# A build-time list scheduler for an eight-core vision kernel gets new stage durations

## The chip, the cores and the metric

The program runs on all 8 cores of one Trainium2 chip. Each core computes 16 of the 128 images on its own; no core waits for another. The metric is the device time of the slowest core in microseconds (us), median of several runs, lower is better.

## The reference, cut to what matters

```python
def reference(x, cls_tok, conv_w, conv_b, W_proj, W_filt, Wg, W1, b1, W2, b2, ln_g, ln_b, out_g, out_b):
    # x: (128, 64, 64, 128) float32
    y = depthwise_conv3x3(x, conv_w) + conv_b          # padding 1
    h = mean_over_8x8_windows(y).reshape(128, 64, 128) # 64 tokens of 128 channels
    h = concat([broadcast(cls_tok), h], axis=1)        # 65 tokens
    # token mixing: three stages of causal FFT convolution with gates
    z = einsum('btw,wvs->btvs', layernorm(h), W_proj)  # s = 0..3
    y = z[..., 0]
    for i in range(3):
        y = irfft(rfft(y) * Ff[..., i]) * z[..., i + 1]
    h = h + y
    # feed-forward (FFN): 8 experts, 128 -> 512 -> 128, the best 2 weighted
    xn = layernorm(layernorm(h), ln_g, ln_b)
    o = gelu(xn @ W1[e] + b1[e]) @ W2[e] + b2[e]       # for all e
    conf = top-2 weights of softmax(xn @ Wg)
    return h + layernorm(layernorm(h) + sum_k conf_k * o[top_k], out_g, out_b)
```

## The kernel before

A core's 16 images are 8 tiles of two images (128 tokens each). A tile is loaded as 8 row loads of 512 KB (`load_x`), 4.2 MB in all, into one of three buffers of `xb`. The tiles form five groups of 1, 2, 2, 2 and 1 tiles (`GROUP_TILES`), numbered 0 to 4; tiles 1 and 2 are group 1, 3 and 4 are group 2, 5 and 6 are group 3, and 7 is group 4.

**What is done for a tile.** Convolution and pooling are reduced to window sums. Five adds of 128x1024 (`rows`, line 553) sum the rows of a window; the set `POOL_ROWS` says which of them run on POOL and which on DVE. Nine column adds (`cols`, line 595, POOL), three transposes (`stat_T`, line 767, PE) and three copies (`stat_copy`, ACT) follow. A buffer is free for a new tile when the tile's last `stat_T` is done.

**What is done for a group.** `conv`: 25 terms on DVE over the window sums (lines 1085 to 1090; each term one instruction over the group's tiles), dispatched in eight parts. `pool` (DVE, line 1143), `pool_T` (PE, line 775), `h0` (ACT), `stats0` (DVE, lines 989 to 1000), `std0` (POOL, line 565), `xp` (ACT). Then, three times per tile, `dft` (PE), `products` (DVE, lines 1157 and 1165), `idft` (PE), `y` (DVE, line 1170). Then `h1` (DVE), `std1` (POOL), `xhat` (ACT), `xhat_T` (PE), `xn` (ACT), `xn_lo` (DVE, line 1183). The FFN follows: for each expert two `ffn1` (PE) with a `gelu` (ACT) each, one `ffn2` per tile (PE), one `scale` (ACT) and one `add` (POOL, line 652). Beside it run `top2` and `confs` (DVE, to line 1041), `conf_T` (PE, line 822) and `bias` (PE). At the end `out_stats` (DVE), `out_std` (POOL), `out_norm` (ACT), `affine` (POOL, lines 575 to 581) and `store` (issued by ACT, line 975). Group 0 also needs the expert weights, 4 MB (`load_w`), which ACT and POOL split into two parts each (`split_hi`, `split_lo`, line 636).

**Order.** Each engine has one program and runs it strictly in order; waits between engines are semaphores. The order of the stages in the programs of PE, DVE, ACT and POOL is computed when the kernel is built. `stage_graph()` (line 105) lists every stage by `put(engine, ns, urgency, stage, g, k, after)`. `order_of_stages()` (line 274) simulates: of all stages whose predecessors are placed it takes the one with the smallest pair of (start time plus `PATIENCE` of its kind, urgency plus `SHIFT` of its kind). A start is the later of the engine's free time and the predecessors' ends, plus `HOP` = 280 ns when they are on another engine. So the earliest start decides, and the urgency only between equal starts. The durations `ns` are used for nothing else. Of the kinds in the stretches below, `rows` and `cols` have a patience of 300 ns, `conv` 600 and the mixing kinds none; `affine` has the shift -20.

**Loads.** SP's program is written out by hand, and so does not come from the scheduler: constants, tile 0, mixer constants, tiles 1 and 2, a wait for `stat_T` of tile 1, the weights (into the upper half of tile 1's buffer), tile 3, the first four rows of tile 4, then a wait for all of group 0's `ffn1` and for the 8 `split_hi` and 8 `split_lo` (line 533), then the other four rows of tile 4 and tiles 5 to 7, each after the `stat_T` of three tiles before. Rows are loaded in the order 0, 7, 1, 3, 2, 4, 5, 6; the first row add needs rows 1 and 3, so it needs the fourth load of its tile.

## Time and profile before

| what | us |
|---|---|
| median of 3 runs | 295.41 |
| lowest and highest run | 293.04, 297.46 |
| span of the profiled execution, slowest core (core 1) | 290.1 |
| spans of the 8 cores | 283.5 to 290.1 |
| busy: PE, DVE, POOL, ACT | 215.9, 187.0, 175.9, 118.5 |
| read from HBM, per core | 39.11 MB |

The profile is of one execution, and its rows tell of core 1 where no other core is named. Its total time is not listed apart; its span is 290.1 us, 2.9 below the lowest run and 5.3 below the median. A timeline row gives start, duration, engine, line, operation, names, and in brackets the idle time of the engine before the instruction with what ended it. Rows of equal kind in succession are merged (x8).

### The profile page before, as it was taken

To read this page: it belongs to the slowest core of one execution; us is meant where nothing else is said; L and a number is where in the kernel's file an instruction comes from. 1 tells how busy PE (TensorE), PEld (TensorE's weight loads), DVE (VectorE), ACT (ScalarE), POOL (GpSimd) and SP (SyncE) were. 2 spreads that over 40 slices of the span, in tenths; PEclk is the share of its full clock that TensorE was granted. 3 is DMA by queue.
4 is the path that set the end of the run, shared out by engine and by line. 5 is a ranking of instruction groups with operands and counts; after the bars stand their busy time and mean duration, and the time that the engine had idled before them with its cause. 6 is when DMAs were issued, how large, how long until landed. Compare 5 with 4: busy or idle time off the path is not lost.

```text
span 290.1 us, 4689 instructions; the slowest of 8 cores (283.5 to 290.1 us)
## 1 busy us (share of the span) xinstructions
PE 215.9 (74%) x1573; PEld 193.7 (67%) x1573; DVE 187.0 (64%) x518; ACT 118.5 (41%) x324; POOL 175.9 (61%) x210
## 2 busy tenths in 40 slices
PE   0587073866597879827899886875799999999990
PEld 0267071755496778617778885864689889989990
DVE  0216998479983599998948989999996333331000
ACT  0240011122566511134444446535515964576760
POOL 3269756977656697987897969935502451214423
PEclk9999665999759989975999999799999999999998
DMA  2999999999979976999999950000000000000000
GB/s 81 232 243 233 242 243 238 244 222 218 264 193 263 248 210 166 245 243 250 247 251 257 254 139 2 1 0 2 19 0 2 0 3 18 2 1 2 18 1 9
DMA packets 15384, 39.94 MB, mean 138 GB/s; under 512 B 2784, under 2 KB 4864, under 8 KB 15360
## 3 DMA queue, kind: packets, MB, share of 16 engines
q1 hardware_dynamic: 14144, 39.11, 55.7%
q10 hardware_dynamic: 1216, 0.53, 0.9%
q8 instruction: 12, 0.20, 0.3%
q14 instruction: 12, 0.10, 0.1%
HBM read 39.11 MB, written 0.53 MB: 137 GB/s over the span
## 4 chain that ended last, share of the span: by engine, by line
DVE 20%; PE 20%; SPq 18%; DMA 18%; POOL 9%; issue 6%; ACT 5%; ACTq 1%; POOLq 0%; DVEq 0%
PE bank L666 20%; DMA xb<-in_x 18%; DVE pooled L1090 11%; SPq L510 10%; POOL xb L595 3%; SPq L524 3%; ACT hid L837 3%; DVE xb L553 3%; POOL xb L553 2%; SPq L515 2%; SPq L525 2%; ACTq L975 1%; DVE prod L1165 1%; DVE prod L1157 1%; POOL ot L578 1%
## 5 line engine op out<-in xcount | busy, mean ns | idle before, releaser
L837 ACT ACTIVATE hid<-bank,b1s 128x256 f32<-128x256 f32 (+2 forms) x160 | 58.0, 433 | 53.9 <-PE bank L666 48.9
L1090 DVE SCALAR_TENSOR_TENSOR pooled<-stat,coef,pooled 128x252 f32<-128x252 f32 (+5 forms) x115 | 68.3, 654 | 0.0
L666 PE MATMUL bank<-w2s,hid 128*128 128x128 f32 x512 | 67.9, 282 | 0.2 <-ACT scaled L837 0.2
L666 PEld LDWEIGHTS bank<-w2s,hid 128*128 128x128 f32 x512 | 63.3, 197 | 1.7 <-issue 1.5
L595 POOL TENSOR_TENSOR xb<-xb 128x128 f32<-128x128 f32 (+1 forms) x72 | 53.6, 751 | 9.1 <-DMA xb<-in_x 3.9
L652 POOL TENSOR_TENSOR acc<-acc,scaled 128x256 f32<-128x256 f32 (+1 forms) x40 | 25.7, 643 | 48.3 <-ACT scaled L837 47.2
L553 POOL TENSOR_TENSOR xb<-xb 128x1024 f32<-128x1024 f32 x16 | 38.2, 2391 | 15.5 <-DMA xb<-in_x 8.5
L666 PE MATMUL bank<-xn_hi,w_hi 128*128 128x256 f32 (+1 forms) x128 | 40.5, 316 | 6.4 <-DVE xn_lo L1183 4.2
L553 DVE TENSOR_TENSOR xb<-xb 128x1024 f32<-128x1024 f32 x24 | 33.8, 1414 | 14.2 <-DMA xb<-in_x 13.9
L666 PE MATMUL bank<-xn_lo,w_hi 128*128 128x256 f32 (+1 forms) x128 | 37.1, 290 | 0.0
L666 PE MATMUL bank<-xn_hi,w_lo 128*128 128x256 f32 (+1 forms) x128 | 37.0, 289 | 0.0
L666 PEld LDWEIGHTS bank<-xn_hi,w_hi 128*128 128x128 f32 x128 | 25.9, 202 | 8.0 <-DVE xn_lo L1183 4.3
L837 ACT ACTIVATE stat<-bank 128x384 f32<-128x384 f32 x24 | 11.8, 492 | 37.2 <-PE bank L767 30.8
L666 PEld LDWEIGHTS bank<-xn_lo,w_hi 128*128 128x128 f32 x128 | 26.0, 203 | 0.0
L666 PEld LDWEIGHTS bank<-xn_hi,w_lo 128*128 128x128 f32 x128 | 25.8, 202 | 0.0
L837 ACT ACTIVATE scaled<-bank,conf 128x128 f32<-128x128 f32 x64 | 20.5, 382 | 9.8 <-PE bank L666 8.8
L666 PE MATMUL bank<-wc,ident_sb 128*128 128x128 f32 x180 | 24.1, 290 | 0.0
L666 PEld LDWEIGHTS bank<-wc,ident_sb 128*128 128x128 f32 x180 | 23.2, 208 | 0.0
L1165 DVE TENSOR_TENSOR prod<-prod 128x128 f32<-128x128 f32 x48 | 20.4, 466 | 0.8
L1157 DVE TENSOR_TENSOR prod<-bank,filt_re 128x256 f32<-128x256 f32 x24 | 10.1, 419 | 16.5 <-PE bank L666 16.5
L666 PE MATMUL bank<-prod,idft_sb 128*128 128x128 f32 x96 | 16.6, 292 | 5.2 <-DVE prod L1165 4.9
L767 PE MATMUL bank<-ident_sb,xb 128*128 128x128 f32 x72 | 14.2, 314 | 7.6 <-POOL xb L595 6.5
(129 smaller groups left out, 308.6 us busy)
## 6 DMA issues: line engine op xcount, KB each, us to landing
xb<-in_x SPq DMA_DIRECT2D x64, 512.0 KB, 20.6
xb<-in_w SPq DMA_DIRECT2D x8, 256.0 KB, 7.7
w2s<-in_w SPq DMA_DIRECT2D x8, 256.0 KB, 7.6
out_dram<-ot ACTq DMA_DIRECT2D x6, 64.0 KB, 2.2
hid<-in_w_proj SPq DMA_DIRECT2D x1, 256.0 KB, 5.4
hid<-in_pe_mats SPq DMA_DIRECT2D x1, 256.0 KB, 5.2
hid<-in_w_filt SPq DMA_DIRECT2D x1, 192.0 KB, 5.4
dft_sb<-in_dft SPq DMA_DIRECT2D x1, 128.0 KB, 15.6
```

The lines of the kernel that those rows point to most:

```text
L510: eng.dma_start(xb[:, t % XBUFS, r, :], row[t * IMG:(t + 1) * IMG, :, r].rearrange("b i j c -> (b i) j c"))\
L515: eng.dma_start(dst, src).then_inc(S["consts_loaded"], 16)
L524: eng.dma_start(w1_stage[:, e, :], w1[:, e, :]).then_inc(w1_loaded[e], 16)
L553: eng.tensor_tensor(xb[:, b, dst, :], xb[:, b, dst, :], xb[:, b, src, :], ALU.add).then_inc(row_sum[b][n], 1)
L595: eng.tensor_tensor(dst, dst, src, ALU.add).then_inc(S["col_sums"], 1)
L652: eng.tensor_tensor(acc[:, g % 2, 0:nt], acc[:, g % 2, 0:nt], scaled[:, k % 2, 0:nt, :], ALU.add)\
L666: return nc.tensor.matmul(o, lhsT, rhs, start=start, stop=stop)
L767: last = nc.tensor.transpose(bank[STAT_BANK][:, n * P:(n + 1) * P], xb[:, t % XBUFS, STAT_ROW[k], a:a + CH], ident[:, :])
L837: return nc.scalar.activation(o, i, f, **kw)
L1090: V.scalar_tensor_tensor(out=dst, in0=src, scalar=coef[:, a, b:b + 1], in1=dst, op0=ALU.mult, op1=ALU.add).then_inc(s, 1)
L1157: V.tensor_tensor(prod[:, 2 * m:2 * m + 2, t], CHAIN[t][:, 0:2 * CH].rearrange("p (z c) -> p z c", z=2), f[:, k, :].unsqueeze(1).to_broadc ...
L1165: V.tensor_tensor(prod[:, m, t], prod[:, m, t], prod[:, 3 - m, t], op)\
```

## The change

Nothing but the second argument of `put` is changed, for most stages. Loads, the text of each stage, `SHIFT`, `PATIENCE`, `POOL_ROWS` and `HOP` are the same. The core of the diff, with `nt` the tiles of the group:

```diff
-    put("DMA", 7500, 0, "load_consts")
+    put("DMA", 8300, 0, "load_consts")
...
-                put("DMA", 1460, 0, "load_w", 0, e, [("stat_T", STAGE_TILE, STAT_ORDER[-1])])
+                put("DMA", 1900, 0, "load_w", 0, e, [("stat_T", STAGE_TILE, STAT_ORDER[-1])])
...
-            put("DMA", 1460 if t or r != LOAD_ORDER[0] else 3000, 0, "load_x", t, r, after)
+            put("DMA", 2110 if t or r != LOAD_ORDER[0] else 4100, 0, "load_x", t, r, after)
...
-                put("POOL" if pool else "DVE", 2340 if pool else 1140, w, "rows_pool" if pool else "rows", t, r,
+                put("POOL" if pool else "DVE", 2350 if pool else 1225, w, "rows_pool" if pool else "rows", t, r,
...
-                    put("POOL", (956, 417, 417)[c], w, "cols", t, (j, c),
+                    put("POOL", (1000, 460, 460)[c], w, "cols", t, (j, c),
...
-                put("ACT", 371, w - 9, "stat_copy", t, j, after)
+                put("ACT", 490, w - 9, "stat_copy", t, j, after)
...
-            put("DVE", (hi - lo) * (128 + 123 * nt), w + 0.4, "conv", g, part,
+            put("DVE", (hi - lo) * (215 + 130 * nt), w + 0.4, "conv", g, part,
...
-        put("DVE", 280 * nt + 400, w, "stats0", g, 0, [("h0", g, 0), old("base", g - 1)])
-        put("POOL", 300 + 164 * nt, w, "std0", g, 0, [("stats0", g, 0)])
+        put("DVE", 350 * nt + 430, w, "stats0", g, 0, [("h0", g, 0), old("base", g - 1)])
+        put("POOL", 500 + 110 * nt, w, "std0", g, 0, [("stats0", g, 0)])
...
-                put("DVE", 1200, w, "products", g, (k, t), [("dft", g, (k, t))])
+                put("DVE", 1480, w, "products", g, (k, t), [("dft", g, (k, t))])
...
-                put("DVE", 203, w, "y", g, (k, t), [("idft", g, (k, t))])
+                put("DVE", 284, w, "y", g, (k, t), [("idft", g, (k, t))])
-        put("DVE", 660 + 413 * nt, w, "h1", g, 0, [("y", g, (STAGES - 1, nt - 1)), old("affine", g - 2)])
-        put("POOL", 540 + 330 * nt, w, "std1", g, 0, [("h1", g, 0)])
+        put("DVE", 750 + 650 * nt, w, "h1", g, 0, [("y", g, (STAGES - 1, nt - 1)), old("affine", g - 2)])
+        put("POOL", 400 + 550 * nt, w, "std1", g, 0, [("h1", g, 0)])
...
-                put("PE", 524 + 64 * nt if g else 435, w + 0.1, "ffn1", g, (e, p), after)
+                put("PE", 672 + 4 * nt if g else 450, w + 0.1, "ffn1", g, (e, p), after)
...
-                put("ACT", 2 * (145 + 107 * nt), w + 0.1, "gelu", g, (e, p), after)
+                put("ACT", 2 * (205 + 113 * nt), w + 0.1, "gelu", g, (e, p), after)
...
-                put("PE", 872, w + 0.2, "ffn2", g, (e, t), after)
-            put("ACT", 250 * nt, w + 0.2, "scale", g, e, [("ffn2", g, (e, nt - 1)), ("confs", g, 0), old("add", *two)])
+                put("PE", 900, w + 0.2, "ffn2", g, (e, t), after)
+            put("ACT", 70 + 310 * nt, w + 0.2, "scale", g, e, [("ffn2", g, (e, nt - 1)), ("confs", g, 0), old("add", *two)])
...
-            put("POOL", 150 + 270 * nt, w + 0.2, "add", g, e, [("scale", g, e), ("base_add", g, 0)])
+            put("POOL", 185 + 270 * nt, w + 0.2, "add", g, e, [("scale", g, e), ("base_add", g, 0)])
...
-        put("ACT", 120, w + 1, "store", g, 0, [("affine", g, 0)])
+        put("ACT", 1100, w + 1, "store", g, 0, [("affine", g, 0)])
```

The other changed entries (`xp`, `xhat`, `xn`, `base`, `h0`, `top2`, the splits, the out stages) rise by 20 to 200 ns each. `affine`, `confs`, `dft`, `idft` and `proj` keep theirs.

## Rows read from the trace of the kernel before

**Rows 1.** The page: busy tenths in 40 slices of 7.25 us, GB/s
```profile
PE   0587073866597879827899886875799999999990
DVE  0216998479983599998948989999996333331000
GB/s 81 232 243 233 242 243 238 244 222 218 264 193 263 248 210 166 245 243 250 247 251 257 254 139 2 1 0 2 19 0 2 0 3 18 2 1 2 18 1 9
```

**Rows 2.** Busy time by stretch: start:end, length, each engine, PE clock, DMA share, GB/s
```profile
89.90:101.20 11.30, 8.15 (x59) 6.73 (x58) 3.41 (x11) 6.09 (x20) 8.88 (x15) 1.00 1.03 252
101.20:148.30 47.10, 36.62 (x250) 30.67 (x250) 43.54 (x109) 14.43 (x38) 40.35 (x43) 0.86 0.94 229
148.30:153.40 5.10, 4.18 (x35) 3.82 (x34) 0.00 (x0) 2.99 (x8) 4.94 (x6) 1.00 1.02 247
153.40:181.00 27.60, 22.79 (x186) 21.26 (x185) 26.00 (x53) 13.62 (x39) 22.43 (x22) 1.00 0.65 161
181.00:209.00 28.00, 20.19 (x139) 17.83 (x139) 27.59 (x74) 12.94 (x34) 17.68 (x21) 0.94 0.03 6
209.00:282.30 73.30, 70.73 (x589) 67.56 (x589) 26.15 (x125) 44.30 (x133) 22.21 (x36) 1.00 0.02 5
282.30:290.10 7.80, 0.00 (x0) 0.00 (x0) 0.69 (x5) 0.86 (x2) 2.55 (x6) 0.82 0.04 8
```

**Rows 3.** Timeline of DVE around the first rows of tile 3
```profile
89.50 0.42 DVE L1143 TENSOR_TENSOR by_ch<-pooled 128x256 f32<-128x256 f32 x1
95.78 1.31 DVE L553 TENSOR_TENSOR xb<-xb 128x1024 f32<-128x1024 f32 x1 [5.86 <-DMA xb<-in_x]
...
100.00 1.22 DVE L553 TENSOR_TENSOR xb<-xb 128x1024 f32<-128x1024 f32 x1 [1.95 <-DMA xb<-in_x]
101.14 0.42 DVE L1157 TENSOR_TENSOR prod<-bank,filt_re 128x256 f32<-128x256 f32 x1
```

**Rows 4.** Timeline of ACT in the same stretch
```profile
91.55 0.38 ACT L837 ACTIVATE h<-bank 128x256 f32<-128x256 f32 x1
```

**Rows 5.** Timeline of DVE around group 2's mixing
```profile
146.72 0.15 DVE L1000 TENSOR_SCALAR shift<-mv 128x2 f32<-128x2 f32 x1
...
153.42 0.42 DVE L1157 TENSOR_TENSOR prod<-bank,filt_re 128x256 f32<-128x256 f32 x1 [5.14 <-PE bank L666]
```

**Rows 6.** Timeline of POOL in the same stretch
```profile
144.44 2.35 POOL L553 TENSOR_TENSOR xb<-xb 128x1024 f32<-128x1024 f32 x1
146.74 0.46 POOL L575 TENSOR_TENSOR ot<-ot,out_gr 128x128 f32<-128x128 f32 x1
...
149.77 0.71 POOL L565 TENSOR_TENSOR rstd<-rstd,neg_half 128x2 f32<-128x2 f32 x1
```

**Rows 7.** Timeline of ACT in the same stretch
```profile
149.16 1.15 ACTq L975 DMA_DIRECT2D out_dram<-ot  x2
...
151.85 1.28 ACT L837 ACTIVATE xp<-bank,rstd 128x512 f32<-128x512 f32 x2
```

**Rows 8.** Timeline of PE in group 2's FFN, the instructions after waits
```profile
190.26 0.28 PE L822 MATMUL bank<-ident_sb,conf 128*16 128x128 f32 x1 [2.74 <-DVE conf L1041]
...
199.84 0.45 PE L775 MATMUL bank<-ident_sb,by_ch 128*128 128x128 f32 x2 [3.04 <-DVE by_ch L1143]
```

**Rows 9.** Timeline of DVE, eight and seven terms of two-tile convolutions
```profile
123.35 7.31 DVE L1090 SCALAR_TENSOR_TENSOR pooled<-stat,coef,pooled 128x256 f32<-128x256 f32 x8
...
190.13 2.81 DVE L1090 SCALAR_TENSOR_TENSOR pooled<-stat,coef,pooled 128x224 f32<-128x224 f32 x7
```

**Rows 10.** Timeline of core 7's DVE, the first row add of tile 3
```profile
94.31 1.23 DVE L553 TENSOR_TENSOR xb<-xb 128x1024 f32<-128x1024 f32 x1 [7.39 <-DMA xb<-in_x]
```

**Rows 11.** Timeline of core 4's DVE, the first product of group 2
```profile
148.05 0.42 DVE L1157 TENSOR_TENSOR prod<-bank,filt_re 128x256 f32<-128x256 f32 x1 [5.15 <-PE bank L666]
```

**Rows 12.** Timeline of POOL, the last weight split
```profile
108.46 1.27 POOL L636 TENSOR_TENSOR w_lo<-xb,w_hi 128x512 fp32r<-128x512 f32 x1
```

**Rows 13.** Busy time by stretch, after the first half of tile 4 was issued
```profile
108.00:110.00 2.00, 2.00 (x12) 2.00 (x11) 1.97 (x5) 0.37 (x1) 2.00 (x4) 0.55 0.20 74
```

More of the change, by code:

```diff
@@ L179, in stage_graph @@
                     after.append(("stat_copy", t, STAT_ORDER[i - 1]) if i else ("stat_copy", t - 1, STAT_ORDER[-1]))
-                put("PE", 330, w - 9, "stat_T", t, j, after)
+                put("PE", 340, w - 9, "stat_T", t, j, after)
                 after = [("stat_T", t, j)]
@@ L187, in stage_graph @@
             need = STAT_ORDER[max(v for c, v in CONV_NEEDS.items() if c <= lo) - 1]
[L188 removed]
+            put("DVE", (hi - lo) * (215 + 130 * nt), w + 0.4, "conv", g, part,
                 [("stat_copy", last_t, need), ("cls_start", 0, 0), old("pool", g - 1)])
         w = urgency - 10
[L192 removed]
+        put("DVE", 160 + 133 * nt, w, "pool", g, 0, [("conv", g, CONV_PARTS[-1]), old("proj", g - 1)])
         put("PE", 110 * nt, w, "pool_T", g, 0, [("pool", g, 0), old("xn", g - 1)])
[L194 removed]
+        put("ACT", 175 + 107 * nt, w, "h0", g, 0, [("pool_T", g, 0), old("h1", g - 1)])
         put("PE", 860 * nt, w, "proj", g, 0,
             [("pool", g, 0), old("conf_copy", g - 1), old("base_add", g - 1)])
[L197 to L198 removed]
+        put("DVE", 350 * nt + 430, w, "stats0", g, 0, [("h0", g, 0), old("base", g - 1)])
+        put("POOL", 500 + 110 * nt, w, "std0", g, 0, [("stats0", g, 0)])
         for t in range(nt):
[L200 removed]
+            put("ACT", 690, w, "xp", g, t, [("std0", g, 0), ("proj", g, 0), old("h1", g - 1)])
         for k in range(STAGES):
@@ L214, in stage_graph @@
             after.append(("xn_lo", g - 1, 0))
-        put("ACT", (2 if g else 1) * (240 + 107 * nt), w, "xn", g, 0, after)
+        put("ACT", (2 if g else 1) * (330 + 115 * nt), w, "xn", g, 0, after)
         if g:
-            put("DVE", 70 + 133 * nt, w, "xn_lo", g, 0, [("xn", g, 0)])
-        put("ACT", 390 * nt, w + 0.5, "base", g, 0, [("std1", g, 0), ("xn", g, 0), old("out_norm", g - 2)])
+            put("DVE", 160 + 133 * nt, w, "xn_lo", g, 0, [("xn", g, 0)])
+        put("ACT", 60 + 415 * nt, w + 0.5, "base", g, 0, [("std1", g, 0), ("xn", g, 0), old("out_norm", g - 2)])
         put("PE", 220 * nt, w, "gate", g, 0, [("xn", g, 0)])
-        put("DVE", 600 + 165 * nt, w + 0.5, "top2", g, 0, [("gate", g, 0)])
+        put("DVE", 750 + 165 * nt, w + 0.5, "top2", g, 0, [("gate", g, 0)])
         put("ACT", 100, w, "tanh", g, 0, [("top2", g, 0)])
@@ L224, in stage_graph @@
         put("PE", 110, w, "conf_T", g, 0, [("confs", g, 0)])
-        put("ACT", 160, w, "conf_copy", g, 0, [("conf_T", g, 0), old("bias", g - 1)])
+        put("ACT", 270, w, "conf_copy", g, 0, [("conf_T", g, 0), old("bias", g - 1)])
         put("PE", 220 * nt, w, "bias", g, 0, [("conf_copy", g, 0)])
-        put("DVE", 70 + 133 * nt, w + 0.5, "base_add", g, 0, [("bias", g, 0), ("base", g, 0)])
+        put("DVE", 160 + 133 * nt, w + 0.5, "base_add", g, 0, [("bias", g, 0), ("base", g, 0)])
         w = urgency
@@ L264, in stage_graph @@
             put("ACT", 60, 5, "cls_store", after=[("cls_affine", 0, 0)])
-        put("DVE", 280 * nt + 400, w + 1, "out_stats", g, 0, [("add", g, NE - 1), old("out_norm", g - 1)])
-        put("POOL", 540 + 165 * nt, w + 1, "out_std", g, 0, [("out_stats", g, 0)])
-        put("ACT", 390 * nt, w + 1, "out_norm", g, 0, [("out_std", g, 0), old("store", g - 1)])
+        put("DVE", 350 * nt + 430, w + 1, "out_stats", g, 0, [("add", g, NE - 1), old("out_norm", g - 1)])
+        put("POOL", 700 + 200 * nt, w + 1, "out_std", g, 0, [("out_stats", g, 0)])
+        put("ACT", 60 + 415 * nt, w + 1, "out_norm", g, 0, [("out_std", g, 0), old("store", g - 1)])
         put("POOL", 3 * (215 + 270 * nt), w + 1, "affine", g, 0, [("out_norm", g, 0)])
-        put("ACT", 120, w + 1, "store", g, 0, [("affine", g, 0)])
+        put("ACT", 1100, w + 1, "store", g, 0, [("affine", g, 0)])
     return stages
```

11 lines of the change are left out of this document (4 added, 7 removed).

## The prediction

> **What bounds the kernel now.** I read the page's slices first: which engine is full when. They show two halves. Up to slice 24 (about 172 us) the core's DMA runs at 240 to 250 GB/s with one dip, and no engine is full all the time; after it DVE is full until about slice 30, and then PE is full until the end [rows 1]. Then I cut the span at the places where the limit changes and read the busy time of each stretch [rows 2]. From 101.2 us DVE works 43.5 of 47.1 us, stands still for 5.1, then works 26.0 of 27.6 and 27.6 of 28.0. From 209.0 PE works 70.7 of 73.3, and the last 7.8 are the tail of the last group, one operation behind the other. So the end is set by a chain of two full engines: what DVE loses between 90 and 209 us reaches the end, and so does what PE loses after group 2's FFN has begun. DMA does not set the end: it is over by 173 us, while DVE is 30 us and more behind with work on tiles 5 to 7.
>
> Third came the timelines at the holes of that chain.
>
> First hole: DVE pools group 1 until 89.92, and its next instruction is the first row add of tile 3, which waits for a load until 95.78 (5.86 idle) [rows 3]. `stats0` of group 1 stands behind it. Its input `h0` was there at 91.93 [rows 4]. The second row add waits 1.95 more, and the first product comes at 101.14 [rows 3].
>
> Second hole: DVE has `stats0` of group 2 done at 146.87, and the first product of group 2 comes only at 153.42 (5.14 idle) [rows 5]. POOL did a row add, then the three `affine` steps of group 0, then an `add`, and began `std0` of group 2 at 149.77 [rows 6]. ACT stood at `store` of group 0 and issued it at 149.16 (1.15), and then `gelu` went ahead of `xp` at 151.85 [rows 7]. On core 4 this hole is 5.15 as well [rows 11], so it comes from the order. The first hole is 7.39 on core 7 [rows 10], so it follows each core's loads.
>
> Third, PE in group 2's FFN waits 2.74 for `confs` ahead of `conf_T` and 3.04 for `pool` ahead of `pool_T` [rows 8], both DVE work, with FFN matmuls standing behind in PE's program.
>
> **What the change does, part by part.** Nothing is added or removed: 4689 instructions before and after, the same waits, the same SP program. All of its effect is which stage is behind which.
>
> *Loads.* At the measured 240 to 243 GB/s [rows 1] a row of 524,288 bytes takes 2.16 to 2.18 us; the table had 1.46 and gets 2.11. By hand, the fourth row of tile 3, which the first hole waits for, is due in the plan at 7.5 + 3.0 + 7x1.46 + 1.4 + 16x1.46 + 8x1.46 + 4x1.46 = 63.0 us by the old numbers, and at 8.3 + 4.1 + 7x2.11 + 1.4 + 16x2.11 + 8x1.90 + 4x2.11 = 86.0 by the new, if no buffer makes it wait. The trace has it at 95.7. The old plan thus saw this row there 33 us too early and put it ahead of the mixing of group 1. In the new one, `stats0` goes first if the plan has it ready before 86.0, that is, if the plan's compute is at least 6 us ahead of the real 91.93. It should be: POOL's and DVE's durations in the table are still those of mostly undisturbed instructions (475 ns for a two-tile term, where eight took 0.91 each [rows 9]). I take it that `stats0` goes first. Its chain then starts at 92.0 in place of 97.1 (95.78 + 1.31, the end of the row add), 5.1 earlier. The row adds still have to be fitted in, 1.31 + 1.22, of which I charge 1.1 to the chain: **4.0 us**. Bounds: 0 (the order stays, or the 4 us are waited for at the next load), and 7.8 (both idle times, 5.86 + 1.95).
>
> Would a later load eat it? The second half of tile 4 waits for the last `split_lo`, at 108.46 [rows 12], and DMA ran at a share of 0.20 meanwhile [rows 13]. In the old plan tile 3 is early, so POOL got `cols` and `rows` of tile 3 ahead of the last two splits. With tile 3 later, the splits go before it, and the hole in the loads (some 2 us) closes. I price it at nothing by itself, since the loads end 30 us before DVE is through with them; it is the cover for the 4.0. If it does not close, group 2's rows arrive when they do now and up to 4 us of the gain are lost.
>
> *Durations of DVE.* A two-tile conv term goes from 374 to 475 ns, products from 1200 to 1480, `y` from 203 to 284. With a slower DVE in its plan, the scheduler sees `confs` and `pool` ready later, and puts `ffn1` and `ffn2` that are ready in front of `conf_T` and `pool_T`. This works on the third hole: 2.74 + 3.04 = 5.8. Work to fill it is at hand (behind both waits the trace has ready `ffn1` or `ffn2`). I take two thirds, **4.0 us**; bounds 0 and 5.8. It counts since PE is full from 209 on, so matmuls done earlier shorten the end.
>
> *ACT and POOL.* `store` goes from 120 to 1100, `stat_copy` from 371 to 490, `std0` for two tiles from 628 to 720, `affine` stays. These say nothing on which of a row add, `affine` and `std0` comes first in the second hole: the earliest start decides, and all three become ready within 3 us of each other [rows 6]. **0 us**; bounds: a gain of 5.1, or a second such hole elsewhere (below). The two DMA issues of each `store` move with it; their cost on ACT (1.15) is unchanged.
>
> *A cost of a new order.* DVE and POOL slow each other down. Eight two-tile terms took 7.31 us while POOL ran row adds, and seven took 2.81 while it was idle: 0.91 against 0.40 [rows 9]. A shift of two terms under POOL's work costs 1.0: **-1.0 us**; bounds +3 and -7 (six and fourteen of the 115 terms).
>
> The Trainium skill explains this (SBUF — State Buffer, Who interferes with whom): a DVE operation with both inputs in SBUF and a GpSimd operation that reads SBUF exclude each other, and the loser stands for the whole instruction. The trace agrees: the 0.51 us between the two means is a wait. By that rule a duration "read from a trace" holds a share of the neighbour's work, and a table of such durations is true for the old order alone; were it the whole story, the sum would be that of the first rival.
>
> Sum: 4.0 + 4.0 + 0 - 1.0 = 7.0 us. From the span 290.1 this gives 283.1. The median of the runs is 5.3 above this span, so I expect **288.4**, 2.4% below the median. (Against the lowest run, 2.9 above the span, it would be 286.0.)
>
> **Rivals.**
>
> *Nothing arrives (0.17).* DVE gets to the next load, or to POOL, sooner and waits there; or fourteen more terms run under POOL: 14 x 0.51 = 7.1 eats the 7.0. For it: POOL is busy 40.4 of the 47.1 us after 101.2 [rows 2], so group 2's `cols` can't come much earlier. Against it: the third hole is not touched by this. 295.4, between 292 and 298. If the order at the first hole stays too, the result is the same.
>
> *Both holes go (0.13).* If `std0` of group 2 gets ahead of `affine` and of the row add, 5.1 more are won: 283.3.
>
> *Slower (0.28).* A new order makes new holes of the second kind: POOL begins a row add (2.35) or `affine` (it and the `add` behind it held POOL from 146.74 to 149.77 [rows 6]) just before `stats0` of the next group ends, with `std0`, `xp`, `dft` and DVE's products behind it, and ACT stands at a `store`. One such hole is 5.1 on every core [rows 5, 11]. The places are groups 1 and 3, which have none of this kind now. Two of them cost 10.2, and with 4.0 kept from the first hole that is 6.2: 301.6. With no gain at all it would be 305.6. It decides as soon as there are two. For it: `SHIFT` and `PATIENCE` are unchanged while all starts move, and `affine` keeps its shift of -20. Against it: the two-tile `std0` is expected at a time nearer to the real one.
>
> **How the numbers follow.** My forecast has 0.42. Its own range is 285 to 292: the bounds of the terms with one of the two gains missing or full. A difference of about 2% (5.9 us) is what a measurement of this kernel can tell. Of the 0.42, 0.27 lie below 289.5 and 0.15 above. Faster by over 2%: 0.27 + 0.13 = 0.40. Within 2%: 0.15 + 0.17 and 0.03 of the slower case = 0.35. Slower by over 2%: 0.25. The range goes from 282 to 303; it leaves out the lowest part of the third case (0.03) and the slower case beyond one and a half holes with no gain (0.15).
>
> **What would show it.** Right: in DVE's timeline, `bn<-h` of group 1 stands before the first row add of tile 3, and the product of group 1 comes by 97 to 98; the last `split_lo` is done before 100 and no DMA share under 0.9 appears between 100 and 115; PE has no wait over 1.5 us before L822 and L775 in group 2; the busy PE stretch begins 6 to 8 us earlier and the last matmul ends near 275. Wrong: an idle time of DVE over 3 us before a product in group 1 or 3, with POOL in `xb` or `ot` while it lasts; or busy times of lines 1090 and 1165 that rise above 68 and 20 us in sum. If DVE waits for loads after 101 us for more than 2 us in sum, the cover that I claimed for the first term is not there.

## The result, and the profile after

| what | before | after |
|---|---|---|
| median of the runs, us | 294.95 (4 runs) | 298.60 (4 runs) |
| lowest and highest run | 293.04, 297.46 | 298.42, 299.25 |
| ratio, 95% interval | | 1.0174 (1.0100 to 1.0248) |
| span of the profiled slowest core | 290.1 (core 1) | 297.0 (core 3) |
| spans of the 8 cores | 283.5 to 290.1 | 294.7 to 297.0 |
| busy: PE, DVE, POOL, ACT | 215.9, 187.0, 175.9, 118.5 | 223.4, 195.1, 171.8, 119.1 |

The changed kernel is 1.7% slower (the interval goes from 1.0 to 2.5%). 288.4 was predicted. The ratios here and below leave out executions in a slower state of the chip, so they are not the quotients of the medians. On the slowest cores PE works 7.5 us longer and DVE 8.1 us longer on the same 4689 instructions. Most of PE's 7.5 is the choice of core: core 1 had the least PE work of the eight before, core 3 the most after. The medians over the eight cores of the profiled execution (a median without further words is always such a one) are 218.6 and 219.8 us for PE, 186.8 and 191.4 for DVE, at a mean clock of 0.91 and 0.88. The page of the changed kernel, same slices as [rows 1] (now of 7.4 us), with the TensorE clock:

```profile
PE   0689387634899980585999955994998399999990
DVE  0449884759966988399797999999597522423000
PEclk9999789955599997556699996997899579999997
GB/s 122 212 239 233 243 246 247 248 291 261 155 208 258 252 210 267 263 260 265 273 264 269 15 0 3 0 2 0 12 9 0 0 19 2 2 0 3 0 19 9
```

The stretches of [rows 2], the sixth now to the last matmul at 289.2 instead of 282.3:

```profile
89.90:101.20 11.30, 11.09 (x92) 9.27 (x90) 8.42 (x16) 6.58 (x17) 10.90 (x15) 1.00 1.04 258
101.20:148.30 47.10, 30.27 (x177) 26.14 (x177) 37.50 (x87) 11.57 (x29) 35.47 (x38) 0.71 1.00 255
148.30:153.40 5.10, 5.01 (x36) 4.09 (x35) 5.07 (x5) 3.45 (x10) 5.09 (x4) 1.00 1.03 267
153.40:181.00 27.60, 22.65 (x190) 21.69 (x187) 24.41 (x57) 13.84 (x37) 21.66 (x21) 0.98 0.39 100
181.00:209.00 28.00, 21.42 (x134) 18.25 (x135) 27.62 (x67) 11.32 (x31) 18.95 (x20) 0.80 0.00 1
209.00:289.20 80.20, 73.91 (x597) 71.22 (x595) 31.43 (x135) 46.61 (x135) 23.84 (x38) 0.93 0.03 6
```

The four microseconds from 105, in which DMA's share falls in both kernels, first before, then after:

```profile
105.00:109.00 4.00, 4.00 (x23) 3.82 (x24) 3.36 (x9) 0.00 (x0) 4.00 (x6) 0.67 0.54 167
```

```profile
105.00:109.00 4.00, 3.24 (x28) 2.44 (x27) 3.10 (x6) 0.00 (x0) 3.84 (x5) 1.00 0.66 172
```

Three readings. The first hole is filled: from 89.9 to 101.2 DVE works 8.4 us instead of 3.4, PE 11.1 instead of 8.2. The lead is lost in the next stretch: DVE works 37.5 of the 47.1 us where it worked 43.5, and PE issues 177 matmuls at a clock of 0.71 where it issued 250 at 0.86. And the 6.9 us at the end fall behind 209.0: there PE has about as many matmuls left as before (597 and 589 records), and its stretch is 80.2 instead of 73.3 us long, of which it stands still 6.3 instead of 2.6 (+3.7) and works 73.9 instead of 70.7 (+3.2, clock 0.93 instead of 1.00). By the medians over the cores it is +5.0 and +4.4, with 16 matmuls more left at 209. The gap in the loads is shorter and comes earlier, but it is not gone. It was from 105 to 111.5 and is from 105.5 to 108.5 (share 0.30 in its lowest half microsecond), so the stretch of [rows 13], 108 to 110, now lies behind it with a share of 0.99. From 100 to 115 the mean share is 0.94 instead of 0.74.

DVE of the changed kernel around the old first hole and behind it [rows 3]:

```profile
86.11 0.42 DVE L1143 TENSOR_TENSOR by_ch<-pooled 128x256 f32<-128x256 f32 x1
88.97 0.49 DVE L989 BATCH_NORM_STATS2 bn<-h 128x6 f32<-128x128 f32 x2 [2.44 <-ACT h L837]
...
93.88 0.42 DVE L1157 TENSOR_TENSOR prod<-bank,filt_re 128x256 f32<-128x256 f32 x1 [2.78 <-PE bank L666]
...
97.70 1.27 DVE L553 TENSOR_TENSOR xb<-xb 128x1024 f32<-128x1024 f32 x1
...
123.68 0.61 DVE L1085 TENSOR_SCALAR pooled<-stat,coef,cb 128x288 f32<-128x288 f32 x1 [5.57 <-ACT stat L837]
124.21 2.45 DVE L1087 TENSOR_SCALAR pooled<-stat,coef 128x288 f32<-128x288 f32 x1
```

`stats0` of group 1 is ahead of the row adds and the first product comes at 93.88, 7.3 us earlier. Only part of that comes from this hole. `pool` of group 1 itself began at 86.11 instead of 89.50, and from there to the product it is 7.8 us instead of 11.6. By the medians over the cores the product is 4.4 us earlier (93.0 for 97.4), of which 3.0 were won before `pool` of group 1; `pool` of group 0 is 4.4 us earlier already. All of it is gone by `pool` of group 2, which begins at 145.1 instead of 141.1. In between, DVE stands for 5.57 us at the convolution of group 2, whose window sums POOL has not done. POOL put other work ahead of them [rows 6, 12]:

```profile
104.38 1.26 POOL L636 TENSOR_TENSOR w_lo<-xb,w_hi 128x512 fp32r<-128x512 f32 x1
105.61 0.50 POOL L575 TENSOR_TENSOR ot<-ot,out_gr 128x128 f32<-128x128 f32 x1
...
107.13 4.90 POOL L553 TENSOR_TENSOR xb<-xb 128x1024 f32<-128x1024 f32 x2
...
113.38 1.30 POOL L575 TENSOR_TENSOR cls_xf<-cls_xf,out_gr 1x128 f32<-1x128 f32 x1 [0.51 <-DVE cls_xf L1004]
...
115.83 4.07 POOL L595 TENSOR_TENSOR xb<-xb 128x384 f32<-128x384 f32 x4
...
124.08 2.41 POOL L553 TENSOR_TENSOR xb<-xb 128x1024 f32<-128x1024 f32 x1
...
146.72 0.91 POOL L652 TENSOR_TENSOR acc<-acc,scaled 128x256 f32<-128x256 f32 x1 [7.32 <-ACT scaled L837]
```

The tail of group 0 is done at 107 instead of 149, and the class token's output steps (`cls_xf`) at 116 instead of 137. The last columns of tile 3 and the first of tile 4 follow at 115.8; before, they began at 111.95. PE, in groups 2 and 3 [rows 8]:

```profile
190.25 0.28 PE L822 MATMUL bank<-ident_sb,conf 128*16 128x128 f32 x1 [0.37 <-DVE conf L1041]
...
204.76 0.69 PE L775 MATMUL bank<-ident_sb,by_ch 128*128 128x128 f32 x2 [4.59 <-DVE by_ch L1143]
...
227.27 1.06 PE L666 MATMUL bank<-w2s,hid 128*128 128x128 f32 x8
228.74 0.71 PE L666 MATMUL bank<-prod,idft_sb 128*128 128x128 f32 x4 [0.41 <-DVE prod L1165]
233.73 0.69 PE L813 MATMUL bank<-ident_sb,xhat 128*128 128x128 f32 x2 [4.28 <-ACT xhat L837]
235.61 1.02 PE L666 MATMUL bank<-wg,xn_f 128*128 128x8 f32 x4 [1.20 <-ACT xn_f L837]
```

The wait for `confs` shrank to 0.37, that for `pool` of group 3 grew to 4.59, and there is a new one: the last FFN matmuls of group 2 (227.27) are done ahead of group 3's last transform, so PE has nothing left while `h1`, `std1`, `xhat` and `xn` of group 3 run, 5.5 us in two waits.

### The profile page after: what moved, and what is told of

It reads as the page before. It is cut to its first block, busy times and chain, and to the rows that moved or that the text cites. A ratio compares the mean times of both kernels' runs of the same rounds, so it can differ in the third digit from the quotient of the medians.

```text
span 297.0 us, 4689 instructions; the slowest of 8 cores (294.7 to 297.0 us)
## 1 busy us (share of the span) xinstructions
PE 223.4 (75%) x1573; PEld 200.5 (68%) x1573; DVE 195.1 (66%) x518; ACT 119.1 (40%) x324; POOL 171.8 (58%) x210
## 4 chain that ended last, share of the span: by engine, by line
PE 38%; DVE 27%; POOL 20%; issue 7%; ACT 4%; SPq 2%; DMA 1%; POOLq 0%; ACTq 0%; DVEq 0%
PE bank L666 35%; DVE pooled L1090 11%; POOL xb L595 6%; DVE xb L553 4%; POOL w_lo L636 3%; POOL xb L553 2%; POOL acc L652 2%; PE bank L767 2%; DVE prod L1165 2%; SPq L515 2%; DVE prod L1157 1%; POOL rstd L565 1%; DVE pooled L1085 1%; DMA ln_bc<-in_ln_b 1%; DVE by_ch L1143 1%
## 5 line engine op out<-in xcount | busy, mean ns | idle before, releaser
L837 ACT ACTIVATE hid<-bank,b1s 128x256 f32<-128x256 f32 (+2 forms) x160 | 58.4, 432 | 44.3 <-PE bank L666 43.5
L666 PE MATMUL bank<-w2s,hid 128*128 128x128 f32 x512 | 69.6, 285 | 0.4 <-ACT scaled L837 0.4
L666 PEld LDWEIGHTS bank<-w2s,hid 128*128 128x128 f32 x512 | 64.5, 200 | 2.0 <-issue 1.5
L1090 DVE SCALAR_TENSOR_TENSOR pooled<-stat,coef,pooled 128x252 f32<-128x252 f32 (+5 forms) x115 | 63.2, 612 | 3.4 <-ACT stat L837 3.4
L652 POOL TENSOR_TENSOR acc<-acc,scaled 128x256 f32<-128x256 f32 (+1 forms) x40 | 27.7, 692 | 57.5 <-ACT scaled L837 56.8
L595 POOL TENSOR_TENSOR xb<-xb 128x128 f32<-128x128 f32 (+1 forms) x72 | 51.5, 722 | 10.7 <-DVE xb L553 6.6
L666 PE MATMUL bank<-xn_hi,w_hi 128*128 128x256 f32 (+1 forms) x128 | 42.5, 332 | 3.3 <-DVE xn_lo L1183 3.3
L666 PE MATMUL bank<-xn_lo,w_hi 128*128 128x256 f32 (+1 forms) x128 | 39.0, 305 | 0.0
L666 PE MATMUL bank<-xn_hi,w_lo 128*128 128x256 f32 (+1 forms) x128 | 38.9, 304 | 0.0
L553 DVE TENSOR_TENSOR xb<-xb 128x1024 f32<-128x1024 f32 x24 | 31.5, 1319 | 0.0
L666 PEld LDWEIGHTS bank<-xn_hi,w_hi 128*128 128x128 f32 x128 | 28.0, 219 | 4.4 <-DVE xn_lo L1183 3.5
L666 PEld LDWEIGHTS bank<-xn_lo,w_hi 128*128 128x128 f32 x128 | 28.1, 220 | 0.0
L666 PEld LDWEIGHTS bank<-xn_hi,w_lo 128*128 128x128 f32 x128 | 27.8, 217 | 0.0
L1165 DVE TENSOR_TENSOR prod<-prod 128x128 f32<-128x128 f32 x48 | 24.0, 539 | 0.8
L666 PE MATMUL bank<-wc,ident_sb 128*128 128x128 f32 x180 | 24.1, 291 | 0.0
L666 PEld LDWEIGHTS bank<-wc,ident_sb 128*128 128x128 f32 x180 | 22.9, 206 | 0.0
L767 PEld LDWEIGHTS bank<-ident_sb,xb 128*128 128x128 f32 x72 | 10.0, 167 | 18.3 <-POOL xb L595 14.1
```

Of the source, the lines that this page charges most:

```text
L553: eng.tensor_tensor(xb[:, b, dst, :], xb[:, b, dst, :], xb[:, b, src, :], ALU.add).then_inc(row_sum[b][n], 1)
L595: eng.tensor_tensor(dst, dst, src, ALU.add).then_inc(S["col_sums"], 1)
L652: eng.tensor_tensor(acc[:, g % 2, 0:nt], acc[:, g % 2, 0:nt], scaled[:, k % 2, 0:nt, :], ALU.add)\
L666: return nc.tensor.matmul(o, lhsT, rhs, start=start, stop=stop)
L767: last = nc.tensor.transpose(bank[STAT_BANK][:, n * P:(n + 1) * P], xb[:, t % XBUFS, STAT_ROW[k], a:a + CH], ident[:, :])
L837: return nc.scalar.activation(o, i, f, **kw)
```

## The experiments

All edits are of order only; line numbers shift in kernels with inserted lines (L676 to L690 is L666). `moved(engine, before, *keys)` puts stages ahead of one on the same engine, behind the scheduler. "Typical core" is the middle one of the 8 spans, its median over a kernel's runs; for the kernel before it is 287.0 to 287.6 in the five sets of runs.

### Loads and compute durations apart

```diff
 # e1_loads_only: only the three "DMA" entries take the new durations
 # e2_all_but_loads: only these three keep the old ones
```

> The kernel before with only the four durations of loads changed (8300, 1900, 2110, 4100); all compute entries old. Theory 1 (the plan's true load times are what pulls group 0's FFN, its output steps and the weight splits ahead of the window sums of tiles 3 and 4): the same picture as in the changed kernel, 296 to 300 us, the copy of tile 4's first sums at 121 us or later. Theory 2 (the durations of DVE, PE and ACT rearrange PE's program around conf_T and so cost the time): no loss, 292 to 296 us.

> The changed kernel with the four durations of loads set back. Theory 1: the loss is gone, 291 to 296 us, and DVE waits again for the fourth row of tile 3 (5 us or more on a core with late loads). Theory 2: the loss stays, 297 to 300 us.

Measured: loads alone 301.19 us, ratio 1.0323 (1.0175 to 1.0470), typical core 296.2. All but the loads: 320.43 us (316.88 to 322.28), 8 to 9% above the kernel before, typical core 312.7, with PE waits of 7.7 and 5.5 us as early as group 0 and 1:

```profile
80.09 0.48 PE L813 MATMUL bank<-ident_sb,xhat 128*128 128x128 f32 x1 [7.68 <-ACT xhat L837]
106.85 0.69 PE L775 MATMUL bank<-ident_sb,by_ch 128*128 128x128 f32 x2 [5.48 <-DVE by_ch L1143]
```

Neither half of the table is good. The whole is far better than the compute half and no worse than the load half, whose interval overlaps its own. Both theories failed here: the loads alone came out above the 296 to 300 us of the first, and no theory had 320 us. The effect of the durations does not add up entry by entry; only an order as a whole can be judged.

### Window sums first, and PE's wait filled, in the changed kernel

```diff
 # m1_window_sums_first, on top of the changed kernel
+moved("POOL", ("rows", 4, 1), ("affine", 0, 0), ("cls_affine", 0, 0))
+moved("ACT", ("gelu", 1, (0, 0)), ("store", 0, 0), ("cls_store", 0, 0))
+moved("DVE", ("products", 1, (2, 1)), ("rows", 3, 4))
 # m3_pe_fills_conf, on top of the changed kernel
+moved("PE", ("conf_T", 1, 0), ("ffn1", 1, (2, 0)), ("ffn1", 1, (2, 1)), ("ffn2", 1, (0, 1)), ("stat_T", 4, 1))
+moved("ACT", ("conf_copy", 1, 0), ("gelu", 1, (2, 0)), ("gelu", 1, (2, 1)), ("stat_copy", 4, 1))
```

> The changed kernel with, by hand, POOL's affine of group 0 and of the class token after the column adds of tile 4's first two sums, the two stores on ACT after their copies, and the last row add of tile 3 one stage earlier on DVE. Theory 1: DVE's hole of 5.57 us ahead of group 2's convolution shrinks to 1 to 3 us, pool of group 2 comes 2 to 4 us earlier, and the time falls by as much, to 294.5 to 297. Theory 2 (PE's stand at conf_T and its low clock set when group 2's last sums arrive): the hole shrinks, but pool of group 2 stays at 151 us and the time at 298 to 299.

> The changed kernel with, on PE, two ffn1, one ffn2 and the last stat_T of tile 4 ahead of conf_T of group 1, and ACT's gelu and stat_copy to match. Theory 2: PE does not stand 3.49 us ahead of conf_T, the last sums of tile 4 are copied at 138 to 141 in place of 146.1 us, POOL's hole of 7.3 us closes to under 4, pool of group 2 comes 3 to 6 us earlier and the time falls to 293 to 296. Theory 1: the holes on PE and POOL close, but DVE, which started group 2's convolution late, is not through earlier: pool of group 2 moves by under 2 us, 297 to 299.

Measured: 301.85 us, 1.0314 (1.0163 to 1.0464), and 299.47 us, 1.0238 (1.0144 to 1.0331). Both gains expected by the theories (294.5 to 297 and 293 to 296 us) stayed away, and both runs are above the other theory's range too (up to 299). The first moved DVE's wait (5.57 became 2.98 and 3.68) and made `h1` of group 1 later, 120.5 instead of 116.0 by the medians. The second brought the last window copy of tile 4 7.7 us earlier, PE's wait for `confs` of group 1 fell from 3.49 to 0.46 and POOL's at the `add` from 7.32 to 1.86, and nothing came of it at the end. The wait of 5.57 us is thus not repaired by this edit, and a cut in time below shows that with it the slowest core need not be later.

### The three holes of the prediction, one by one, in the kernel before

```diff
 # b1_first_hole
+moved("DVE", ("rows", 3, 0), ("stats0", 1, 0))
+moved("DVE", ("rows", 3, 1), ("products", 1, (0, 0)), ("products", 1, (0, 1)))
+moved("POOL", ("cols", 3, (2, 0)), ("std0", 1, 0))
+moved("ACT", ("gelu", 0, (5, 0)), ("xp", 1, 0), ("xp", 1, 1))
+moved("PE", ("stat_T", 3, 2), ("dft", 1, (0, 0)), ("dft", 1, (0, 1)))
 # b2_second_hole
+moved("POOL", ("affine", 0, 0), ("std0", 2, 0))
+moved("ACT", ("store", 0, 0), ("xp", 2, 0), ("xp", 2, 1))
+moved("ACT", ("gelu", 1, (4, 0)), ("store", 0, 0))
+moved("PE", ("ffn2", 1, (2, 0)), ("dft", 2, (0, 0)), ("dft", 2, (0, 1)))
 # b3_third_hole
+moved("PE", ("conf_T", 2, 0), ("ffn1", 2, (2, 0)), ("ffn1", 2, (2, 1)))
+moved("PE", ("pool_T", 3, 0), ("ffn2", 2, (2, 0)), ("ffn2", 2, (2, 1)))
 # b4_all_holes: all of these
```

> The kernel before with only the first hole edited by hand: stats0 and the first two products of group 1 ahead of the row adds of tile 3 on DVE, std0 ahead of two column adds on POOL, xp ahead of two gelu on ACT, dft ahead of a stat_T on PE. The prediction's first term: 4.0 us less (ratio 0.986), since DVE stays full from there on. The rival (what is won is waited for again, at the sums of tiles 3 and 4 that POOL makes): products of group 1 begin 4 to 7 us earlier, but group 2's convolution starts where it did, and the time changes by under 1 us.

> The kernel before with only the second hole edited: std0 of group 2 ahead of affine of group 0 on POOL, xp ahead of gelu and of the store on ACT, dft ahead of two ffn2 on PE. If DVE sets the end from there on, the idle time of 5.14 us falls to under 2 and the time by 3 to 4 us (ratio 0.988). The rival: it is waited for again ahead of group 3 or 4, and the time changes by under 1 us.

> The kernel before with only PE's program edited: two ffn1 ahead of conf_T of group 2, two ffn2 ahead of pool_T of group 3. The prediction's second term: 4.0 us less (ratio 0.986), since PE is full from 209 us on. The rival (the start of group 3's FFN hangs on DVE's chain through xn_lo at 228.6 us, and PE just runs out of group 2's matmuls earlier): PE stands 3 to 5 us ahead of group 3's first ffn1, and the time changes by under 1 us.

> The three hand edits together on the kernel before. The prediction's terms: 4.0 + 3.7 + 4.0 = 11.7 us less (ratio 0.960). The rival: what DVE's chain wins for the groups 2 and 3 counts alone, 2 to 5 us (0.983 to 0.993).

| run | ratio | 95% interval | typical core, us |
|---|---|---|---|
| first hole | 0.9970 | 0.9929 to 1.0010 | 287.1 |
| second hole | 0.9940 | 0.9886 to 0.9995 | 286.6 |
| third hole | 1.0006 | 0.9949 to 1.0063 | 287.9 |
| all three | 0.9990 | 0.9943 to 1.0037 | 287.2 |

None brings what its hole is long, and all expectations of 3 us and more were missed. The edit for the first hole fills it only in part: in its DVE program the two products stand ahead of the second row add of tile 3, but still behind the first, which waits for a load. Its median first product is at 97.6, as before (97.4). So for the first term the new order up to 105 us, below, is the better test. The other two edits did what they should. In the second run the wait before group 2's product fell from 5.15 to 2.15 and the product came 3.5 us earlier (medians), of which 0.5 was left at `pool` of group 3. In the third the waits before `conf_T` and `pool_T` fell from 2.70 and 3.02 to 1.29 and 0.57. In the run on the first one, on its slowest core, `stats0` runs at 92.42 and the first product at 99.49, but DVE waits in between and behind:

```profile
92.42 0.49 DVE L1005 BATCH_NORM_STATS2 bn<-h 128x6 f32<-128x128 f32 x2 [5.02 <-ACT h L853]
96.61 1.34 DVE L569 TENSOR_TENSOR xb<-xb 128x1024 f32<-128x1024 f32 x1 [3.04 <-DMA xb<-in_x]
99.49 0.42 DVE L1173 TENSOR_TENSOR prod<-bank,filt_re 128x256 f32<-128x256 f32 x1 [1.54 <-PE bank L682]
...
106.98 1.95 DVE L1181 TENSOR_TENSOR prod<-prod 128x128 f32<-128x128 f32 x2
...
120.65 2.76 DVE L569 TENSOR_TENSOR xb<-xb 128x1024 f32<-128x1024 f32 x1 [1.13 <-DMA xb<-in_x]
```

`h1` of group 1 ends at 119.5 on this core (118.9 on core 1 before). What was done earlier meets POOL (1.95 us for two adds that take 0.49 undisturbed) and the next loads.

Where the third edit's gain goes can be seen on core 0, before and in this run:

```profile
205.00:210.00 5.00, 4.01 (x33) 3.82 (x34) 4.90 (x18) 1.18 (x4) 0.72 (x1) 1.00 0.00 0
```

```profile
205.00:210.00 5.00, 3.89 (x22) 3.89 (x23) 4.47 (x15) 1.94 (x6) 0.81 (x1) 0.66 0.06 13
```

Between 200 and 207 us PE now waits 0.77 for `xp`, 1.31 for POOL and 1.59 for a product, where it waited 1.59 before, and from 205 to 210 it does 22 matmuls at a mean clock of 0.66 instead of 33 at 1.00. On cores 0 to 3 it takes 30.4 to 31.8 us from `pool_T` of group 3 to its first `ffn1`, instead of 29.1 to 29.7.

### Cuts in time: old and new order put together

The new order is laid over the old one up to a time, or behind it. `HEAD` holds, for each engine, the stages that began before that time in the trace of the kernel that it comes from; what is left follows in the other order.

```diff
 ORDER = order_of_stages()
+for engine, head in HEAD.items():
+    ORDER[engine][:] = head + [key for key in ORDER[engine] if key not in head]
```

> The new order up to the stages that began by 105 us in the trace of the changed kernel, and behind that every stage that is left in the old order. It tells in which stretch the time of the changed kernel is lost. Theory of the middle (the new order of what follows 105 us puts FFN work of groups 0 and 1 and the tail of group 0 ahead of the window sums of tiles 3 to 5): the first stretch brings its small gain and the loss is not yet there, so about 293 us, ratio 0.99 to 1.00. Theory of the start (the damage is done by what the new order put first before 105 us, the weight splits and experts 4 to 7 of group 0 ahead of tile 3's rows and columns): about 298 to 299, ratio 1.015. Theory of the end (groups 2 and 3 after 150 us): 293 to 294.

> The new order up to the stages that began by 125 us, which takes in DVE's wait of 5.6 us before the convolution of group 2 at 118 to 124 us and the tail of group 0 that POOL does ahead of the column sums, and the old order behind it. If that wait is what costs the 3 us between the cuts at 105 (0.997) and 150 (1.008): pool of group 2 at about 151, ratio 1.006 to 1.010, 296 to 297 us. If the order from 125 to 150 costs it (DVE's xn_lo, top2 and confs of group 1 between the convolution's parts, POOL's wait of 7.3 us with tile 5's columns behind it): pool of group 2 at about 148, ratio 0.995 to 1.00.

> The new order up to the stages that began by 150 us, the old one behind. Theory of the middle: pool of group 2 comes at about 151 as in the changed kernel (144 before) and the end is 298 to 299, ratio 1.015. Theory of the start: the same 298. Theory of the end: 293 to 295, since the old order of the last half would make up what was late at 150.

> The new order up to the stages that began by 205 us (pool of group 3 at 204.7), the old order of group 3's mixing and all that follows behind it. Theory of the mixing (in the new order PE does the last experts of group 2 ahead of the transforms of group 3, so the mixing takes 17 us in place of 14, and PE has nothing left while h1, std1, xhat and xn of group 3 run): h1 of group 3 at about 228 in place of 231.4, PE's wait before xhat_T of group 3 (4.3 us) gone, about 295.5 us, ratio 1.005. Rival (the end follows from pool of group 3, which is 4.9 us late at 205 already, whatever comes behind): 298 to 299, ratio 1.015.

> The old order up to the stages that began by 105 us in the trace of the kernel before, the new one behind. The small gain of the first stretch is gone. Theory of the middle: 298 to 300, ratio 1.015 to 1.02, with pool of group 2 at 150 or later. Theory of the start: 294 to 295, ratio 1.00. Theory of the end: 298.

> The old order up to the stages that began by 150 us, the new one behind. Theories of the start and of the middle: 294 to 295, ratio 1.00, with products of group 2 after the same 5 us of idle time. Theory of the end: 298 to 299, with PE running dry before group 3's FFN as in the changed kernel.

> The reverse: the old order up to the stages that began by 200 us (pool of group 3 at 199.8), the new order of group 3's mixing and of all that follows. Theory of the mixing: pool of group 3 stays at about 200, h1 of group 3 comes at 227 in place of 223.7, PE waits over 3 us before xhat_T or gate of group 3, about 298 us, ratio 1.012. Rival (the loss is upstream): 294 to 295, ratio 1.00.

| new order | ratio | 95% interval | typical core, us |
|---|---|---|---|
| none (before) | 1 | | 287.5 |
| up to 105 us | 0.9972 | 0.9930 to 1.0014 | 288.7 |
| up to 125 | 0.9973 | 0.9935 to 1.0012 | 290.2 |
| up to 150 | 1.0076 | 1.0025 to 1.0127 | 291.2 |
| up to 205 | 1.0135 | 1.0063 to 1.0207 | 293.1 |
| all (after) | 1.0174 | 1.0100 to 1.0248 | 294.6 |
| from 200 on | 1.0104 | 1.0031 to 1.0177 | 292.4 |
| from 150 on | 1.0146 | 1.0049 to 1.0243 | 293.8 |
| from 105 on | 1.0413 | 1.0313 to 1.0514 | 302.0 |

Up to 125 us nothing is lost in the time that counts, DVE's wait of 5.6 us included, and nothing is won. From there on each stretch loses: 1.0% from 125 to 150, 0.6% to 205, 0.4% behind. The interval up to 150 lies clear of that up to 125, and the whole clear of both; the last two steps are within their intervals. The typical core loses 1 to 2 us in every stretch, 7.1 in all, more than the slowest does: before, the slowest core was 3 to 4 us behind the middle one, after 2.1, so the cores lie closer together in the new order. Of the 1.0% between 125 and 150, only 1.0 us is in the typical core; the rest is a slowest core that lies farther from it (3.7 instead of 1.6 us). The losses do not add up either: up to 150 costs 0.8% and from 150 on 1.5%, the whole 1.7%. The new order behind the old head at 105 is the worst of all, where 1.5 to 2% was expected: an order fits the one ahead of it or doesn't.

The slowest cores from 125 to 150 us, with the new order up to 125 and up to 150:

```profile
125.00:150.00 25.00, 13.20 (x79) 11.91 (x79) 24.15 (x48) 7.66 (x22) 15.03 (x13) 0.65 1.04 242
```

```profile
125.00:150.00 25.00, 19.78 (x109) 18.61 (x108) 22.55 (x46) 9.42 (x27) 14.95 (x14) 0.65 1.03 249
```

PE's clock is as low and POOL works as little in the first, which does 30 matmuls less in this stretch, and yet it is the faster kernel. So neither the low clock nor POOL's idle time there accounts for the 1.0% by itself. What differs is DVE, which works 24.2 of 25 us instead of 22.6.

The new order of group 3's mixing, with all that follows it, was tested from both sides. Put behind the old head (from 200 on), it costs 1.0%, and PE's two new waits appear as in the changed kernel:

```profile
232.77 0.69 PE L823 MATMUL bank<-ident_sb,xhat 128*128 128x128 f32 x2 [4.29 <-ACT xhat L847]
234.66 1.02 PE L676 MATMUL bank<-wg,xn_f 128*128 128x8 f32 x4 [1.20 <-ACT xn_f L847]
```

DVE ends `h1` of group 3 later for it. The last instruction of `h1` in before, in this run and in the changed kernel, three traces:

```profile
223.50 0.16 DVE L1000 TENSOR_SCALAR shift<-mv 128x4 f32<-128x4 f32 x1
```

```profile
230.26 0.16 DVE L1010 TENSOR_SCALAR shift<-mv 128x4 f32<-128x4 f32 x1
```

```profile
231.23 0.16 DVE L1000 TENSOR_SCALAR shift<-mv 128x4 f32<-128x4 f32 x1
```

Taken out of the changed kernel (new up to 205), both waits are gone (PE reaches `xhat_T` without one), but the run gains only 0.4%; 1.0135 was measured where 1.005 was expected. PE waits inside the mixing instead:

```profile
208.22 0.71 PE L676 MATMUL bank<-xp,dft_sb 128*128 128x128 f32 x4 [1.16 <-ACT xp L847]
...
211.99 0.71 PE L676 MATMUL bank<-prod,idft_sb 128*128 128x128 f32 x4 [1.59 <-DVE prod L1175]
```

So that order is enough to lose 1.0%, but once `pool` of group 3 is late, the old one gives little back: there the rival, that the loss lies upstream, was nearer.

### A version that starts from these

```diff
 # g1_head_and_second: new order up to 105, and the four moves of b2_second_hole
```

> The new order up to 105 us, the old one behind, and std0 and xp of group 2 ahead of the affine steps and of the store of group 0, as in the run on the second hole. If the gains add up (0.997 and 0.994): 0.991, 292 us. If group 3's FFN waits for the same DVE chain either way, with PE at the low clock behind its waits: 0.995 to 1.00.

293.02 us, 0.9981 (0.9942 to 1.0020), typical core 289.0. Neither gain can be seen in it, nor their sum.

### Does the end hang on h1 of group 3, on PE, or on both?

```diff
 # k0_chain_only, on top of before
+moved("PE", ("ffn1", 3, (0, 0)), ("dft", 3, (0, 0)), ("dft", 3, (0, 1)), ("ffn2", 2, (2, 1)), ("ffn2", 2, (3, 0)), ("stat_T", 7, 1), ("idft", 3, (0, 0)), ("ffn1", 2, (5, 0)), ("dft", 3, (1, 0)), ("idft", 3, (0, 1)),
...
+moved("DVE", ("xn_lo", 3, 0),
...
+    ("h1", 3, 0), ("conv", 4, (16, 20)), ("conv", 4, (20, 22)), ("conv", 4, (22, 25)), ("pool", 4, 0))
+moved("ACT", ("scale", 2, 6), ("xhat", 3, 0), ("gelu", 2, (7, 0)), ("xn", 3, 0), ("gelu", 2, (7, 1)), ("scale", 2, 5), ("base", 3, 0))
+moved("POOL", ("add", 2, 4), ("std1", 3, 0))
 # k1_chain_and_pe: the same with b3_third_hole
```

> Before, with group 3's mixing put first by hand, the opposite of what the new order does: on PE each transform of group 3 ahead of the FFN matmuls of group 2, on DVE the last parts of the convolution of group 4 and its pool behind h1 of group 3, std1 and xhat of group 3 ahead of POOL's and ACT's work for group 2. h1 of group 3 should come at 216 to 218 us on the median core (220.8 before). If h1 of group 3 sets the end alone, the gain passes on: ratio 0.985 to 0.99. If PE is as late as the chain there (FFN of group 2 ends 1.2 us ahead of group 3's first matmul), PE has its FFN of group 2 still to do and the ratio is 0.995 to 1.00.

> The same, and PE's FFN matmuls of group 2 ahead of conf_T and pool_T as in the run on the third hole (1.0006 alone). If PE and the chain tie, the two together give what neither gives alone: 3 to 4 us, ratio 0.985 to 0.99, last matmul of the median core at 275 to 276. If the chain alone sets the end: the same as k0. If PE's low clock or the exclusion of DVE and POOL takes it back: 0.995 to 1.00, and the windows from 180 to 230 us show a clock below 0.9.

Measured: 295.17 us, 0.9994 (0.9920 to 1.0067), typical core 287.0; and 293.88 us, 1.0037 (0.9988 to 1.0086), 287.9. DVE's part did get shorter: from the end of `pool` to the end of `h1` of group 3 it takes 21.7 us instead of 23.7 (medians over the cores). But group 3's first `ffn1` comes at the same time (226.7 in both), since PE ends group 2's matmuls only then. So `h1` alone does not set the end. Filling PE's waits on top of it brings nothing either, so the tie that I expected is not the whole story. The waits before `conf_T` and `pool_T` did fall, to 1.35 and 0.59, but from `pool_T` to the first `ffn1` of group 3 it takes 28.6 us, as with the chain alone. On the slowest core PE waits 3.1 us in seven pieces of 0.2 to 0.9 between 205 and 227 us, for transforms and for `xhat`; before, core 1 waited 2.7 us there in four pieces, so these waits do not explain it. Why the two together bring nothing stays open.

## Why the prediction was wrong

**First term, 4.0 us for the first hole.** Its first step came true: `stats0` of group 1 went first and the first product came earlier. The halves of the table show that the loads' durations do it: with them alone, `stats0` of group 1 stands ahead of tile 3's row adds, and without them DVE waits 6.09 and 1.52 us for tile 3's rows. The size was wrong. The new order up to 105 us, which has this and an earlier group 0 besides, measured 0.3%, 0.8 us, with 0 inside its interval, and its `pool` of group 2 is 2.8 us later than before (medians 143.9 and 141.1). My lower bound of 0 covered it: "the 4 us are waited for at the next load". In the changed kernel DVE waits at 118 to 124 us, for POOL's window sums. The premise under this term, that what DVE loses between 90 and 209 us reaches the end, failed for the second hole as well: 3.5 us won there are 0.5 by `pool` of group 3.

**Closing the gap in the loads as a cover.** I expected the last `split_lo` before 100 us and no share under 0.9 from 100 to 115. It began at 104.38, and the share is 0.66 from 105 to 109: the gap became shorter and did not close. I had the splits going ahead of tile 3's sums and counted it as a gain alone. That the tail of group 0 and the class token's steps would go with them, and make the sums late on POOL, I had not seen.

**Third term, 4.0 us for PE's waits.** This is the step that failed. "It counts since PE is full from 209 on, so matmuls done earlier shorten the end" measured nothing: 1.0006 (0.9949 to 1.0063) by hand, with 3.9 of 5.7 us of the waits filled. In the changed kernel the wait for `confs` went as I said (2.74 to 0.37) and the one for `pool` grew (3.04 to 4.59). From [rows 2] I read that PE was full and took it for the only limit. PE is full there because it has the last experts of group 2 to do while group 3's transforms and then its `h1`, `std1`, `xhat` and `xn` run, the latter 6 us of latency on other engines. Matmuls taken out of that place leave it empty. By hand it stood at the start of the mixing, with the clock at 0.66. In the new order it stands behind the mixing: 5.5 us of waits and the slower clock behind them.

**Second hole at 0.** It shrank from 5.14 to 2.38 in the changed kernel, and closed by hand it is worth 0.6% (0.1 to 1.1%). That the changed kernel is slower all the same says that other losses outweighed it.

**Contention, -1.0 us.** Mis-sized. DVE's busy time rose by 8.1 on the slowest cores and by 4.6 in the median. It is not in the place where I looked: line 1090 fell from 68.3 to 63.2 us. Line 1165 rose from 20.4 to 24.0, and the six casts of line 1024, of two or four numbers per partition, from 1.4 to 4.8. The signs that I set for it, 68 and 20 us, were values that the kernel before had already.

**Rivals.** "Slower" had 0.28 and 301.6 us, and the time lay between it and mine. Its mechanism did not occur: DVE's longest waits before products of groups 1 and 3 are 2.78 and 2.37, below 3. For the part from 200 us on, the loss came from an order that no rival named, FFN work ahead of transforms. A sign of it may be read in the diff: nearly every DVE and POOL stage on the way to a transform was lengthened and `ffn1` for two tiles hardly (652 to 680 ns), so ready matmuls would win the races of the earliest start. This is argued; no run tests it. The range 282 to 303 held the time.

**What stays open.** Which move loses the 1.0% between 125 and 150 us was not tried apart. In that stretch POOL waits 7.32 us at an `add` of group 1 with tile 5's columns behind it, and PE runs at the low clock. Two runs speak against both as the cause: the order up to 125 us has the same clock and as little POOL work and is not slower, and PE's edit for `confs` shortened POOL's wait to 1.86 and gained nothing. Open too are the 0.6% between 150 and 205, and why the cores lie closer together in the new order.

## What to carry to other kernels

A hole on an engine is worth its length only if what stands behind it does not wait again; fill it by hand in the old order and measure, before counting it. Work that is ready and not urgent is the cover of a later latency chain: look for the place where it runs now, and ask what stands there when it is moved ahead. Compare the same core, or the medians over the cores, before reading a difference of two slowest cores. A scheduler that goes by the earliest start can spend this cover first, and here truer durations did not mend that, as each half of them alone (3.2% and 8 to 9% slower) shows.
